# Attention products with V and row sums on 64 by 64 tiles of TensorE, in a near and a far pass

**Profile.** How to read it: one execution, slowest core, us unless ns; L and a number is a source line. 1 busy time by engine, 2 the same in 40 slices (tenths; PEclk the granted TensorE clock), 3 DMA queues, 4 the chain that set the end, 5 groups by cost and what they waited for, 6 DMA issues and landing times. The chain is left out here.

```text
span 1786.5 us, 34636 instructions; the slowest of 8 cores (1727.7 to 1786.5 us)
## 1 busy us (share of the span) xinstructions
PE 1547.9 (87%) x11612; PEld 889.8 (50%) x11612; DVE 637.6 (36%) x1613; ACT 749.0 (42%) x977; POOL 424.1 (24%) x488
## 2 busy tenths in 40 slices
PE   1789997999879998899961899999999998999990
PEld 0333333333323323333330778888888886666670
DVE  0556457523552326632253432222222221000065
ACT  0034644685459796799920321111111112222224
POOL 1120023101310002200023720000000004877760
PEclk9887788788789999999985998888888887888885
DMA  9532113201210051100062858777776569676577
GB/s 177 90 43 36 19 49 77 43 13 31 72 42 20 12 85 48 60 13 1 1 124 65 209 88 153 127 129 130 128 129 103 95 106 256 128 146 116 129 201 266
DMA packets 93575, 167.98 MB, mean 94 GB/s; under 512 B 13408, under 2 KB 58344, under 8 KB 93280
## 3 DMA queue, kind: packets, MB, share of 16 engines
q0 software_dynamic: 43072, 113.04, 35.7%
q1 hardware_dynamic: 50336, 52.73, 9.9%
HBM read 215.29 MB, written 40.21 MB: 143 GB/s over the span
## 5 line engine op out<-in xcount | busy, mean ns | idle before, releaser
L1305 PE MATMUL pGU<-W,XT 128*128 x4524 | 636.8, 303 | 9.6 <-issue 6.5
L730 ACT ACTIVATE PT<-pS 128x1024 bf16<-128x1024 f32 x544 | 527.5, 1049 | 218.0 <-PE pS L569 216.0
L1305 PEld LDWEIGHTS pGU<-W,XT 128*128 128x128 bf16 x4524 | 469.9, 107 | 136.7 <-issue 49.8
L589 PE MATMUL pAV<-PT,Vs 128*64 128x512 bf16 (+3 forms) x1280 | 234.9, 388 | 28.5 <-DVE PT L777 11.6
L569 PE MATMUL pS<-QZ,KT 64*128 64x512 bf16 (+3 forms) x1280 | 223.8, 370 | 20.4 <-ACT PT L730 15.0
L594 PE MATMUL pSum<-PT,ones 128*64 128x512 bf16 (+3 forms) x1280 | 224.8, 372 | 0.0
L1386 ACT ACTIVATE sG<-pGU 128x512 bf16<-128x512 f32 x110 | 64.5, 586 | 381.3 <-PE pGU L1305 381.3
L1248 POOL DMA_INDIRECT ybuf<-ys,dest x156 | 156.8, 1005 | 63.4 <-issue 49.2
L569 PEld LDWEIGHTS pS<-QZ,KT 64*128 64x128 bf16 x1280 | 60.3, 93 | 224.0 <-issue 216.6
L630 PE MATMUL side<-wv_sb,xT 128*128 128x512 bf16 x512 | 147.1, 429 | 26.9 <-DVE kk L931 18.8
L1421 DVE TENSOR_TENSOR hN<-sG,pGU 128x512 bf16<-128x512 bf16 x110 | 74.2, 675 | 257.8 <-ACT sG L1386 256.9
(11 more groups left out here) (228 smaller groups left out, 1276.3 us busy)
## 6 DMA issues: line engine op xcount, KB each, us to landing
W<-w_gu POOLq DMA_DIRECT2D x88, 512.0 KB, 18.7
W<-w_dn POOLq DMA_DIRECT2D x32, 512.0 KB, 6.3
xT<-x_t POOLq DMA_DIRECT2D x32, 256.0 KB, 4.2
xy<-xq SPq DMA_DIRECT2D x16, 512.0 KB, 4.0
out_q<-og SPq DMA_DIRECT2D x16, 512.0 KB, 3.3
hsp<-hT SPq DMA_DIRECT2D x63, 128.0 KB, 4.6
XT<-hsp SPq DMA_DIRECT2D x9, 896.0 KB, 20.5
xP<-xp_t POOLq DMA_DIRECT2D x16, 256.0 KB, 4.3
```

Of the source, the lines that this page charges most:

```text
L589: ins = te.matmul(pAV[64 * i:64 * i + 64, qo:qo + w], V[:, kc, p + 8 * i, :], PT[n % NP][:, 512 * i + po:512 * i + po + w], start=(s == 0) ...
L730: s.activation(PT[n % NP][:], pS[n % 2][:], AF.Exp, bias=0.0, scale=SCALE).then_inc(expd, 1)
L1305: return te.add_instruction(mybir.InstMatmult(name=nc.get_next_instruction_name(), start_tensor_calc=first, stop_tensor_calc=final, tile_s ...
```

**Old kernel.**

| what | value |
|---|---|
| measured, median of 3 | 1758.35 us |
| profiled execution, span of the slowest core | 1786.5 us (cores: 1727.7 to 1786.5) |
| PE busy | 1547.9 us, 87% |
| ACT busy | 749.0 us, 42% |
| DVE busy | 637.6 us, 36% |
| exponentials, L730 | x544, 527.5 us, mean 1049 ns; idle before them 218.0 us, 216.0 of it <- PE pS L569 |
| scores, L569 | x1280, 223.8 us, mean 370 ns |
| products with V, L589 | x1280, 234.9 us, mean 388 ns |
| row sums, L594 | x1280, 224.8 us, mean 372 ns |
| largest group of the experts, L1305 | x4524, 636.8 us |

**Task.**

```python
attn = einsum('bqhc,bkhc->bhqk', L_q, JL_k) * 6.0 ** -0.5      # 16 heads, c = 6
attn = softmax(where(causal, attn, -inf), axis=-1)             # 4096 keys
v    = (x @ W_v + b_v).reshape(B, T, 16, 64)
out  = einsum('bhqk,bkhd->bqhd', attn, v).reshape(B, T, D)
x    = layernorm(x + out @ W_o + b_o)
x    = layernorm(x + moe(x))                                    # 8 experts, top 2
```

**Patch.** The array is used as four tiles of 64 by 64 for scores, products and row sums alike. A score tile is computed in two halves of 64 keys. `pAV` and `pSum` are replaced by `pO[h]`, one bank per head, with the output on partitions 0 to 63 and the row sums on 64 to 127. The contraction over 128 keys is split into a near pass (row half i works for head i) and a far pass (row half i works for head 1 - i), so that two row halves never write one bank in the same pass. Steps are taken in chunks of three, then two: all near products of a chunk in one iteration, all far ones in the next, each pass behind a wait for the pass before. Because a pair's output now lies in two banks, the read-out becomes two copies of 64 partitions where it was one of 128 (four where it was two for the last 8 pairs), and the logarithm becomes two activations. `PT` has six buffers in place of five, and ScalarE's and VectorE's read-out comes one iteration later. An unused constant (`fold`) is no longer loaded, and some small router tiles move to other addresses.

```diff
-NP = 5
+NP = 6
-def attend_at(n):
-    g, p, s = locate(n)
-    return n + LAG + (1 if s == 0 and n else 0)
+def pass_plan():
+    todo = collections.defaultdict(list)
+    for P in range(32):
+        first, left = pair_first(P), SG_STEPS[P // 8]
+        size = 3
+        while left:
+            chunk = range(first, first + size)
+            end = first + size
+            at = first + size - 1 + LAG
+            if at + 1 < STEPS:
+                todo[at] += [("near", m, first) for m in chunk]
+                todo[at + 1] += [("far", m, end) for m in chunk]
+            else:
+                todo[at] += [("whole", m, first) for m in chunk]
+            first, left, size = first + size, left - size, 2
+    return todo
...
-    pAV = ps("pAV", [128, 512], F32)
-    pSum = ps("pSum", [128, 512], F32)
+    pO = [ps("pO%d" % i, [128, 512], F32) for i in range(2)]
...
-                        ins = te.matmul(pS[n % 2][:, 512 * i + po:512 * i + po + w], KT[r, kc * 128:(kc + 1) * 128],
-                                        q[r, qo:qo + w], start=True, stop=True)
+                        for half in range(2):
+                            k0 = kc * 128 + 64 * half
+                            ins = te.matmul(pS[n % 2][64 * half:64 * half + 64, 512 * i + po:512 * i + po + w],
+                                            KT[r, k0:k0 + 64], q[r, qo:qo + w], start=True, stop=True,
+                                            skip_group_check=True)
...
+            def output_pass(n, far):
+                g, p, s = locate(n)
+                if not far:
+                    before_output(n)          # the waits of the old attend(n)
+                flags = dict(start=(s == 0 and not far), stop=(s == SG_STEPS[g] - 1 and far), skip_group_check=True)
                 for kc, qo, w, po in pieces_of(g, s):
                     for i in range(2):
-                        ins = te.matmul(pAV[64 * i:64 * i + 64, qo:qo + w], V[:, kc, p + 8 * i, :],
-                                        PT[n % NP][:, 512 * i + po:512 * i + po + w],
-                                        start=(s == 0), stop=lastone, skip_group_check=True)
+                        rows = slice(64 * i, 64 * i + 64)
+                        h = 1 - i if far else i
+                        probs = PT[n % NP][rows, 512 * h + po:512 * h + po + w]
+                        te.matmul(pO[h][0:64, qo:qo + w], V[rows, kc, p + 8 * h, :], probs, **flags)
+                        ins = te.matmul(pO[h][64:128, qo:qo + w], ones[rows, :], probs, **flags)
+                ins.then_inc(av if far else near_done, 1)
+            # output_whole(n), for the last chunk of all: both heads, 128 by 64 tiles as before
...
-                    for m in todo[n]:
-                        attend(m)
+                    for k, (which, m, fence) in enumerate(todo[n]):
+                        if k == 0 and fence:
+                            te.wait_ge(near_done if which == "far" else av, fence)
+                        if which == "whole":
+                            output_whole(m)
+                        else:
+                            output_pass(m, which == "far")
...
-                P = ends.get(it - LAG - 1)
+                P = ends.get(it - LAG - 2)
...
-                    s.activation(ss[:], pSum[:], AF.Ln).then_inc(logs, 1)
+                    s.activation(ss[0:64, :], pO[0][64:128, :], AF.Ln)
+                    s.activation(ss[64:128, :], pO[1][64:128, :], AF.Ln).then_inc(logs, 1)
...
+                    v.tensor_copy(avs[0:64, :], pO[0][0:64, :])
                     if P < PLOG:
-                        v.tensor_copy(avs[:], pAV[:]).then_inc(av_free, 1)
+                        v.tensor_copy(avs[64:128, :], pO[1][0:64, :]).then_inc(av_free, 1)
                     else:
-                        v.tensor_copy(avs[:], pAV[:])
-                        v.tensor_copy(ss[:], pSum[:]).then_inc(av_free, 1)
+                        v.tensor_copy(avs[64:128, :], pO[1][0:64, :])
+                        v.tensor_copy(ss[0:64, :], pO[0][64:128, :])
+                        v.tensor_copy(ss[64:128, :], pO[1][64:128, :]).then_inc(av_free, 1)
...
-                        P = ends.get(it - 4 - after)
+                        P = ends.get(it - 5 - after)
```

More of the change, by code:

```diff
@@ L238 @@
 LAST_ITER = max(TASKS) + 2
-SMALL = 32
+SMALL = 16
 def _check_plan():
@@ L280, in build_program @@
     masks_h = nc.dram_tensor("masks", [128, 3, 128], BF16, kind="ExternalInput").ap()
-    fold_h = nc.dram_tensor("fold", [128, 128], F32, kind="ExternalInput").ap()
     rowm_h = nc.dram_tensor("rowmask", [128, 8], F32, kind="ExternalInput").ap()
@@ L321, in build_program @@
         with ExitStack() as st1:
-            phase_ab(nc, st1, sem, at, xt_h, xpt_h, xq_h, masks_h, fold_h, rowm_h, ident_h, wkq_h, wv_h, bvb_h, wo_h,
+            phase_ab(nc, st1, sem, at, xt_h, xpt_h, xq_h, masks_h, rowm_h, ident_h, wkq_h, wv_h, bvb_h, wo_h,
                      bob_h, wr_h, wgu_h, ctab_h, tri_h, xdisp_h, xfd_h, ident, epsb, ctab, trib, maccb, WB0, WB1, w_in, PL, planned)
@@ L327, in build_program, with phase_ab @@
     return nc
-def phase_ab(nc, st, sem, at, xt_h, xpt_h, xq_h, masks_h, fold_h, rowm_h, ident_h, wkq_h, wv_h, bvb_h, wo_h,
+def phase_ab(nc, st, sem, at, xt_h, xpt_h, xq_h, masks_h, rowm_h, ident_h, wkq_h, wv_h, bvb_h, wo_h,
              bob_h, wr_h, wgu_h, ctab_h, tri_h, xdisp_h, xfd_h, ident, epsb, ctab, trib, maccb, WB0, WB1, w_in, PL, planned):
@@ L349, in phase_ab @@
     ones = sb("v", "ones", [128, 64], BF16)
-    fold = sb("v", "fold_sb", [128, 128], BF16)
     KT = sb("v", "KT", [128, NKT * 128], BF16)
@@ L393, in phase_ab @@
     s2t32_t = sb("lo", "s2t32", [128, 4, NE], F32)
[L394 to L398, removed]
+    sel32 = sb("end", "sel32", [128, 4, NE], F32)
+    comb32 = sb("end", "comb32", [128, 4, NE], F32)
+    ra32 = sb("v", "ra32", [128, 4, NE], F32)
+    rh32 = sb("v", "rh32", [128, 4, NE], F32)
+    rl32 = sb("end", "rl32", [128, 4, NE], F32)
     selb32 = sb("lo", "selb32", [128, 4, NE], BF16)
@@ L437, in phase_ab @@
     av = sem("av")
+    near_done = sem("near_done")
     av_free = sem("avf")
@@ L458, in phase_ab @@
     ranked = sem("ranked")
-    fold_in = sem("foldin")
     sent = [sem("sent%d" % i) for i in range(NS)]
@@ L499, in _ @@
             gq.dma_start(out=ident[:], in_=ident_h).then_inc(small_in, 16)
-            gq.dma_start(out=fold[:], in_=fold_h).then_inc(small_in, 16)
             gq.dma_start(out=trib[:], in_=tri_h).then_inc(consts, 16)
@@ L568, in scores, with before_output @@
                         r = slice(64 * i, 64 * i + 64)
-                        ins = te.matmul(pS[n % 2][:, 512 * i + po:512 * i + po + w], KT[r, kc * 128:(kc + 1) * 128],
-                                        q[r, qo:qo + w], start=True, stop=True)
+                        for half in range(2):
[3 more added lines that the diff above has]
+                                            skip_group_check=True)
                 ins.then_inc(score, 1)
-            def attend(n):
+            def before_output(n):
                 g, p, s = locate(n)
                 P = 8 * g + p
-                lastone = s == SG_STEPS[g] - 1
                 te.wait_ge(expd, n + 1)
@@ L586, in attend, with output_whole @@
                     te.wait_ge(setup, 1)
+            def output_pass(n, far):
[3 more added lines that the diff above has]
+                flags = dict(start=(s == 0 and not far), stop=(s == SG_STEPS[g] - 1 and far), skip_group_check=True)
                 for kc, qo, w, po in pieces_of(g, s):
                     for i in range(2):
-                        ins = te.matmul(pAV[64 * i:64 * i + 64, qo:qo + w], V[:, kc, p + 8 * i, :],
-                                        PT[n % NP][:, 512 * i + po:512 * i + po + w],
-                                        start=(s == 0), stop=lastone, skip_group_check=True)
+                        rows = slice(64 * i, 64 * i + 64)
[4 more added lines that the diff above has]
+                ins.then_inc(av if far else near_done, 1)
+            def output_whole(n):
+                g, p, s = locate(n)
+                before_output(n)
+                flags = dict(start=(s == 0), stop=(s == SG_STEPS[g] - 1), skip_group_check=True)
                 for kc, qo, w, po in pieces_of(g, s):
[L593 to L596, removed]
+                    for h in range(2):
+                        probs = PT[n % NP][:, 512 * h + po:512 * h + po + w]
+                        te.matmul(pO[h][0:64, qo:qo + w], V[:, kc, p + 8 * h, :], probs, **flags)
+                        ins = te.matmul(pO[h][64:128, qo:qo + w], ones[:], probs, **flags)
                 ins.then_inc(av, 1)
@@ L694, in piece @@
                     te.matmul(side_ps[b][:, 0:8], trib[:, 128:256], maccb[:], start=False, stop=True).then_inc(side, 1)
-            todo = collections.defaultdict(list)
-            for n in range(STEPS):
-                todo[attend_at(n)].append(n)
+            todo = pass_plan()
```

(8 more changed lines are left out.)

**After the run.** Change in run time: +0.98%.

The changed kernel takes 1783.76 us (median of five runs, 1774.75 to 1837.79) against 1760.19 us before: ratio 1.0098, 95% interval 1.0051 to 1.0145. It is about 1% slower, where 1730 us and a gain of 30 us had been forecast. The ratio is not the plain quotient of the two medians, which is 1.0134 and lies inside the interval. The ratio leaves out runs in which one half of the chip was held back, and as both profiled executions were such runs (before: cores 0 to 3 at a mean granted clock of 0.84 to 0.85; after: cores 6 and 7 at 1810.1 and 1836.2 us), traces are compared on cores 4 to 7 of before and cores 0 to 5 of after.

What follows compares the result with a forecast made beforehand. In attention ScalarE's exponentials were taken to bound steps without side work, TensorE those with it. A gain of 39 to 52 us, against 7 for read-out and some 5 for fences, left about 30: 1730 us, between 1692 and 1775.

Steps and rivals of the forecast that it cites:

- The cost of the doubled read-out: Reading the output banks at each of 32 head pairs: about 0.7 us more, a third counted as exposed, 7 us.
- That halves are not cheaper: In the read-out of the output banks, the doubled read was put at about 0.7 us more per head pair.
- ScalarE's slack: In the read-out, the logarithm split in two on ScalarE was said to meet slack there; no cost was given.
- A change of tile shape: On TensorE between scores and products in attention: each change was said to cost about 0.1 us.
- a step with side work: Attention steps joined by a projection or output product, where TensorE binds: each was said to gain 0.13 us.
- 300 to 400 such steps: Of the 544 attention steps, the estimated number with side work, giving a gain of 39 to 52 us.
- The expert stage: The stage behind attention was said to keep its length and only move forward.
- The rival named for the slower side: Four tiles stream as two pairs: 544 attention steps add 109 us, 1867 us; slower by over 2% had chance 0.13.
- the fences: Waits between passes in attention, whose awaited pass ended behind scores: said to cost some 5 us.

**Why the prediction was wrong.**

The forecast was 1730 us, 30 us faster; measured were 1783.76 us, ratio 1.0098 (1.0051 to 1.0145), about 1% slower. The main cause is the read-out of the output banks, which the new layout doubles: put alone into the old kernel the doubling made it 1.0163 times as long (attention stage +33 us), and the changed kernel with the same tiles and passes but an undoubled read-out took 0.9920 of the old one's time (stage -11 us, where the change had +26).

- **The cost of the doubled read-out was the step that failed first.** The prediction put it at 0.7 us per head pair, counted a third of that as exposed, for which it had no measured ground, and came to 7 us. It measured 33 to 36 us, about 1.1 us for each of 32 pairs. In the last 8 pairs two copies become four, so the extra is 1.4 us and not 0.7, and nearly all of it is exposed: TensorE waited 1.78 us for the fourth copy. Products wait in the same queue as the scores behind them, so ScalarE, which paces these steps at 0.92 us, stood idle for 2.0 us or more where it had been 0.6 to 0.7. With the banks given back after two copies in the last group alone, that group went from +15.8 to +1.8 us.
- **The clock was left out.** The added copies last about 28 us in all (24 x 0.69 + 8 x 1.39), so 33 to 36 us is more than all of them laid end to end. Behind the added stalls the granted clock often fell to 0.50: with 0.90 us of TensorE work in 3 us it was 0.50 for the next 3, in which a pass of four matmuls took 0.39 us in place of 0.21. Over the attention stage TensorE spent 75 to 99 us at half clock on the cores of the changed kernel, 47 to 67 before, 71 to 94 in the old kernel with the doubled read-out, and 39 to 60 in the changed kernel with the undoubled one (sums of the traces' clock records). No run held the clock fixed, so how much of the loss it makes is not shown.
- **That halves are not cheaper was assumed, and rightly.** A copy of 64 partitions took 0.68 us, one of 128 took 0.69. What was missed is that it sits between two pairs. The Trainium skill, "TensorEngine Tiling (Array Packing)", section PSUM Bottleneck, says that tiling speeds up TensorE but not the evacuation of PSUM. The trace agrees, and this assignment of tiles to banks even made the evacuation longer: 2.8 us of copies in place of 1.4 in the last group.
- **ScalarE's slack did not help.** The prediction let the split logarithm pass as free. TensorE waited 6.7 us in all for the second half of it, 0.2 us for the undivided one before; that is little, but it was not nothing.
- **The gain was near per step and far too large in sum.** A change of tile shape was said to cost 0.1 us and a step with side work to gain 0.13. It gained 0.09 to 0.10: before, from scores to scores with four projections in between (PE, core 5):

```profile
519.90 0.39 PE L569 MATMUL pS<-QZ,KT 64*128 64x512 bf16 x2
...
521.74 0.39 PE L569 MATMUL pS<-QZ,KT 64*128 64x512 bf16 x2
```

  and after (PE, core 1):

```profile
525.23 0.41 PE L581 MATMUL pS<-QZ,KT 64*64 64x512 bf16 x4
...
526.98 0.41 PE L581 MATMUL pS<-QZ,KT 64*64 64x512 bf16 x4
```

  which is 1.84 and 1.75 us. Of the intervals between exponentials 56 had this length before, and 1.74 us is by far the most frequent one for them after. The Trainium skill, "TensorEngine Tiling (Array Packing)", section Key Properties, says that a change of tiling mode drains TensorE. The trace agrees: from the start of the scores to the start of the products it took 0.32 us with a change of shape and 0.22 without, 0.10 us less.

  But 300 to 400 such steps were assumed, 39 to 52 us. Before the change 249 of the 543 intervals between exponentials were longer than 0.95 us, and 87 of those lie where two pairs meet (the first four of each pair); the other 294 ran at ScalarE's pace, which the change does not touch. At 0.1 us each that is an estimated 16 to 25 us. With the read-out undoubled all that was left of the gain, fences included, was 11 us of the stage. This term was too large by about as much as that of the read-out was too small.
- **The expert stage kept its length, as forecast.** From the last exponential to the end it was 860 to 885 us on cores 4 to 7 before, and 868 and 884 us on cores 4 and 5 after.
- **The rival named for the slower side did not come.** Four tiles running only as two pairs would have made 1867 us. The four matmuls of a pass started within 0.03 us of each other, and the next four 0.21 us later. Its price was rough besides: it put 0.20 us on all 544 steps, though a step that ScalarE paces at 0.94 us would have grown by 0.14 only, and it left the scores at 0.22 us, which are cut into four tiles as well.
- **The longer ring was not the matter either.** With eight buffers of exponentials in place of six the ratio was 1.0105 (1.0062 to 1.0147), like that of the change. ScalarE's 52.5 us of waits for a free buffer went down to 2.6 us, and its waits for scores rose from 139.2 to 175.1 us: the releaser that a wait names is not always its cause.

Open stays how the 11 us divide between scores, products and the two passes. No run shows what the fences cost by themselves, for which the prediction had some 5 us; the stage with tiles and fences and the undoubled read-out was 11 us shorter than before. Why the second group gained nothing with the read-out undoubled (+0.7 us), while the third gained 7.5, stays open too.

**What to carry to other kernels.**

When a product is cut into tiles, first ask which partitions and banks its result will lie on and how many instructions read it out, because a copy costs its length and not its partitions. Here one assignment of tiles to banks costs 1% and another, with the same matmuls, gains 0.8%. And count a gain only on the steps that the faster engine paces: the intervals between the pacing engine's instructions tell how many those are, before anything is built.

**What the runs showed of the hardware that was not expected.**

- A stall can be paid twice. With the read-out doubled in the old kernel TensorE was busy 0.57 of 3 us, and soon after the granted clock was 0.50 (1.2 GHz of 2.4) for 3 us, in which a step took 1.53 us in place of 0.88. It does not follow every time: in the changed kernel two waits of 1.78 us, one pair apart, were followed once by 3 us at 0.50 and once by full speed, and four of the five last long gaps on that core had a stretch at 0.50.
- A copy of 512 fp32 per partition took 0.68 us out of PSUM, for 64 partitions as for 128, and 0.42 us from one SBUF tile to another:

```profile
800.39 0.68 DVE L820 COPY bvb<-pO 128x512 f32<-128x512 f32 x1
801.16 0.42 DVE L822 COPY avs<-bvb 64x512 f32<-64x512 f32 x1
```

  (VectorE of the run that releases the banks early, core 1.)
- Many more weight loads did not stand in the way. From 98 to 890 us TensorE's loads were busy 305.80 us in place of 258.47, for 8951 loads in place of 5303, while its matmuls were busy 673.90 us in place of 703.71 (after, core 1, and before, core 5). With the undoubled read-out and the same number of matmuls the kernel is faster than before, so the added loads cost less than the tiles gain.
